# Crossed attentions: units and scores ahead of the weighted products in each block of TensorE's loop

## The chip, the cores and the metric

The kernel is one program on one core of a Trainium2 chip. The time is the device time of one execution in microseconds (us), from three runs. Engines are called by their names in the profile: PE is TensorE (PEld its weight loads), ACT ScalarE, DVE VectorE, POOL GpSimd, SP the queue that issues most DMAs. They run side by side, each takes its own instructions in the order in which they are written, and they wait for one another by semaphores.

## The reference

Four layers over a sequence x of 2048 tokens of width 256, with a context ctx of 1601 rows of width 256. Each layer adds its result to x. Cut to the third layer, in which the change lies, and the fourth, whose work is mixed into the same loop:

```python
# layer 3: two attentions, crossed, then a gate
Q_char = norm(x) @ Wq_c.T + bq_c;  K_sub = ctx @ Wk_s.T + bk_s;  V_sub = ctx @ Wv_s.T + bv_s
char2sub = softmax(Q_char @ K_sub.T / 16) @ V_sub            # 2048 queries, 1601 keys
Q_sub = ctx @ Wq_s.T + bq_s; K_char = norm(x) @ Wk_c.T + bk_c; V_char = norm(x) @ Wv_c.T + bv_c
sub2char = softmax(Q_sub @ K_char.T / 16) @ V_char           # 1601 queries, 2048 keys
sub2char = interp_linear(sub2char, 2048)                     # 1601 rows stretched to 2048
gate = sigmoid(concat(char2sub, sub2char) @ Wg.T + bg)
x = x + gate * char2sub + (1 - gate) * sub2char
# layer 4: softmax gate over 8 experts, p > 0.3 counted, two products by expert weights
```

## The kernel before

Everything is in fp32 accuracy: each operand of a product is kept as a high and a low part, and a product is three matmuls (high by high, high by low, low by high; `mm3`, L43 to L45, and L2142 to L2144 in the weighted products). The first two layers end near 540 us of the profiled span. What follows is `cross_phase`.

**Blocks.** The work of the two attentions is cut into 112 score blocks, n = 0 to 111. A block is two key tiles of 128 by the queries of one group (one key tile where a group has three tiles of queries, and in the last block of a group of the second attention). Groups in order:

- groups 0 to 4 (blocks 0 to 39, eight each) and group 5 (blocks 40 to 55, three query tiles): the rows of the context as queries, the tokens as keys;
- groups 6 to 13 (blocks 56 to 111, seven each; b = 0 to 6 is a block's place in its group): the tokens as queries, the context as keys. The last block of these groups, b = 6, has one key tile only.

**A block's way.** PE: `score(n)`, called S(n) here, into one of two PSUM banks. ACT: `evacuate(n)` copies it out (L2418). DVE: `maximum(n)` (L2814, L2817). When a group is complete: PE `max_turn` (L2117), DVE `tops` (L2827), ACT `spread_max` (L2428), PE `spread_turn` (L2124). Then DVE `subtract` (L2838), ACT `exponent` (L2433) and `high` (L2440), DVE `low` (L2843), and PE `weighted(n)`, called W(n): it multiplies the exponents by the values and adds into one PSUM bank per query tile. `high(n + 2)` waits for W(n - 1), since the buffer `pt` has three places. When W(n) closes a group, DVE does `finish` for each query tile (L2854 reciprocal, L2868 product). W(n + 1), which opens the next group, waits for that.

**The loop.** PE, ACT and DVE each have an order written by hand. PE's loop runs over n = 0 to 100; S(m) of blocks further ahead (some 4 to 13) stand in `behind[n]`: one in most blocks, two in blocks 27, 30, 31, 50, 65, three in blocks 32 to 34 and 58, none in blocks 35 to 42 and a few more. Blocks 37 to 53 also hold the `later_unit` calls, which make the keys (k), values (v) and one bias column (t) of the second attention; a unit waits until DVE has finished the unit two before it. Behind the loop the last eleven W, and what belongs to them, are written out.

**Work of earlier groups.** In groups 6 to 13 the loop also carries, for the token tiles u and v = u + 1 whose group has just been finished: `turn` (L2178, transposes, b = 0 and 3), and in `closing_step` `interpolate` (L2167, L2168), `gate`, `x_turn` (L2203), `first_products` and `second_product`. The place that matters later is b = 6: `closing_step` calls `first_products(u)` there, which waits for DVE's `x_split(u)` (L2873). In DVE's loop, block n begins:

```python
                        if closes(n):
                            finish(group_of[n], 0)
                        early_step(b, u, v)          # b == 6: x_split(u)
                        if closes(n):
                            for t in range(1, GROUPS[group_of[n]][1]):
                                finish(group_of[n], t)
```

and `finish(g, 0)` waits for `summed`, which W(n) raises behind the matmuls of its first query tile. Blocks of b = 6 with a u are 69, 76, 83, 90 and 97 in the loop.

Names in the profile: `wide` and `bank` are PSUM, `expert_w` holds weights, keys and other operands in turn, `XT` tokens, `CT` context, `Fx`, `X` and `sraw` the places of the score blocks.

Of the kernel before, what the change touches and what calls it, by code (L numbers as in the profile page):

```python
# [40 lines left out]
def mm3(pe, out, wh, wl, xh, xl, first, last):  # L41

    pe.matmul(out, wh, xh, start=first, stop=False)  # L43
    pe.matmul(out, wh, xl, start=False, stop=False)  # L44
    return pe.matmul(out, wl, xh, start=False, stop=last)  # L45


def build(nc, A, out):
    top = ExitStack()
    with top:  # L50
# [1677 lines left out]
        def cross_phase(raw, raw_loaded, folded_dram, fw_hi, fw_lo, K_hi, K_lo, scores_f, kept_s, kept_c):  # L1728
# [16 lines left out]
            def in_cross(g):  # L1745
                return g >= SG

            def chunk(g, t):
                return TAIL if g == SG - 1 and t == 2 else P

            def width(g):
                return sum(chunk(g, t) for t in range(GROUPS[g][1]))
# [13 lines left out]
            def keys_of(n):  # L1766
                g = group_of[n]
                k = (n - first[g]) * per_block(g)
                return range(k, min(k + per_block(g), keys_in(g)))

            def closes(n):
                return n + 1 == first[group_of[n] + 1]

            def opens(n):
                return n == first[group_of[n]]
# [3 lines left out]
            behind = [[] for _ in range(NBLK)]  # L1779
# [13 lines left out]
            def max_step(g):  # L1793
                return -1 if g == 0 else scored_at[first[g + 1] - 1] + 1

            def spread_step(g):
                return -1 if g == 0 else max_step(g) + 1
# [15 lines left out]
            with ExitStack() as ctx:  # L1813
# [35 lines left out]
                def v_hi(k):  # L1849
                    return V_hi[:, k * (D + 2):(k + 1) * (D + 2)]  # L1850

                def v_lo(k):
                    return V_lo[:, k * D:(k + 1) * D]
# [137 lines left out]
                def unit_bank(u):  # L1991
                    return banks[u % 3] if u < NU else banks[u % 2]
# [4 lines left out]
                def units_behind(n):  # L1997

                    return [(UNIT_AT[kind, j], kind, j) for at, kind, j in AHEAD if first[SG - 1] + at == n]

                def post(n):

                    g = group_of[n]
                    q, b = g - SG, n - first[g]
                    return (b, 2 * q - 2, 2 * q - 1) if q >= 0 else (-1, -9, -9)

                def real(i):
                    return 0 <= i < NT
# [33 lines left out]
                def _(pe):  # L2042
# [27 lines left out]
                    def later_unit(u, kind, j):  # L2070
                        bank = unit_bank(u)
                        pe.wait_ge(unit_low, u - 1)
                        if kind == "k":
                            b, h = KS[j]
                            if j == 0:
                                pe.wait_ge(fold_kept_low, 1)
                            x = slice(b * 512, b * 512 + ks_width[b])
                            for c in range(DC):
                                m = mm3(pe, bank[:, 0:ks_width[b]], wk[0][:, c, h * P:(h + 1) * P], wk[1][:, c, h * P:(h + 1) * P],
                                        CT_hi[:, c, x], CT_lo[:, c, x], c == 0, c == DC - 1)  # L2080
                        elif kind == "t":
                            for k in EARLY:
                                x, o = slice(k * P, (k + 1) * P), 2 * (k - EARLY[0])
                                for c in range(DC):
                                    m = mm3(pe, bank[:, o:o + 2], CT_hi[:, c, x], CT_lo[:, c, x], wv[0][:, c, D:D + 2],
                                            wv[1][:, c, D:D + 2], k == EARLY[0] and c == 0, k == EARLY[-1] and c == DC - 1)
                        else:
                            x = slice(j * P, (j + 1) * P)
                            for c in range(DC):
                                m = mm3(pe, bank[:, 0:D + 2], CT_hi[:, c, x], CT_lo[:, c, x], wv[0][:, c, :], wv[1][:, c, :],  # L2090
                                        c == 0, c == DC - 1)
                        m.then_inc(unit_done, 1)

                    def score(n):
                        g = group_of[n]
                        w, x = width(g), slice(GROUPS[g][0] * P, GROUPS[g][0] * P + width(g))
                        q_hi, q_lo = (XT_hi, XT_lo) if in_cross(g) else (CT_hi, CT_lo)
                        if n >= 2:
                            pe.wait_ge(evacuated, n - 1)
                        if in_cross(g):  # L2100
                            pe.wait_ge(unit_low, UNIT_AT["k", min(NKS - 1, 1 + 2 * ((n - NSB) // 2))] + 1)
                        else:
                            pe.wait_ge(unit_low, 6 if n < 6 else 16)
                        for j, k in enumerate(keys_of(n)):
                            y = slice(k * P, (k + 1) * P)
                            for c in range(DC):
                                m = mm3(pe, score_bank[n % 2][:, j * w:(j + 1) * w], K_hi[:, c, y], K_lo[:, c, y], q_hi[:, c, x], q_lo[:, c, x],
                                        j == 0 and c == 0, k == keys_of(n)[-1] and c == DC - 1)
                        m.then_inc(scored, 1)
# [17 lines left out]
                    def weighted(n):  # L2127
                        g = group_of[n]
                        w = width(g)
                        pe.wait_ge(low_done, n + 1)  # L2130
                        if n == 0:
                            pe.wait_ge(unit_low, NU)
                        elif g == SG:
                            pe.wait_ge(unit_low, UNIT_AT["v", keys_of(n)[-1]] + 1)
                        hi, lo = pt[:, n % 3, 0, :], pt[:, n % 3, 1, :]
                        for t in range(GROUPS[g][1]):
                            if opens(n) and g:
                                pe.wait_ge(finished, tiles_before[g - 1] + min(t + 1, GROUPS[g - 1][1]))
                            dst = weighted_bank[t][0:chunk(g, t), :]
                            for j, k in enumerate(keys_of(n)):  # L2140
                                x = slice(j * w + t * P, j * w + t * P + chunk(g, t))
                                pe.matmul(dst[:, 0:D + 2], hi[:, x], v_hi(k), start=opens(n) and j == 0, stop=False)  # L2142
                                pe.matmul(dst[:, 0:D], hi[:, x], v_lo(k), start=False, stop=False)  # L2143
                                m = pe.matmul(dst[:, 0:D + 2], lo[:, x], v_hi(k), start=False, stop=closes(n) and k == keys_of(n)[-1])  # L2144
                            if closes(n) and t + 1 < GROUPS[g][1]:
                                m.then_inc(summed, 1)
                        m.then_inc(weighted_done, 1)
# [23 lines left out]
                    def turn(i):  # L2171
                        pe.wait_ge(finished, NC + i + 1)
                        pe.wait_ge(copied, i + 1)
                        if 0 < i < 13:
                            pe.wait_ge(biased, i)
                        for t, src in enumerate((c2s, inter)):
                            for c in range(DC):
                                m = pe.transpose(jb(i)[:, t * D + c * P:t * D + (c + 1) * P], src[:, i % 2, c * P:(c + 1) * P],  # L2178
                                                 ident[:, :])
                        m.then_inc(turned, 1)  # L2180
# [90 lines left out]
                    score(12)  # L2271
                    for n in range(END_AT):
                        b, u, v = post(n)
                        weighted(n)
                        if b == 0 and real(u):
                            turn(u)
                        if b == 3 and real(v):
                            turn(v)
                        for k in units_behind(n):
                            later_unit(*k)  # L2280
                        for m in behind[n]:
                            score(m)
                        closing_step(b, u, v)
                        for g in range(1, NG):
                            if max_step(g) == n:
                                max_turn(g)
                            if spread_step(g) == n:
                                spread_turn(g)
# [1330 lines left out]
```

## Time and profile before

| | us |
|---|---|
| median of 3 runs | 969.83 (968.83 to 970.75) |
| the profiled execution | 969.94 |
| its span, first to last instruction | 968.1 |
| PE busy in the span | 929.1 (96%) |
| DVE busy | 731.4 (76%) |
| ACT busy | 584.9 (60%) |
| mean granted clock of PE | 0.994 |

The span is 1.84 us shorter than the execution's time. Matmuls are pipelined: each shows some 0.28 us but the next one starts 0.12 us after it, so lengths of stretches of PE's work are taken from start to start, not from the durations.

### The profile page before, as it was taken

What the parts mean: (1) busy time and instruction counts of PE and PEld (TensorE: products, weight loads), DVE (VectorE), ACT (ScalarE), POOL (GpSimd) and SP (SyncE); (2) the same over time, 40 slices, a digit from 0 to 9 for tenths busy, and PEclk for the clock granted to TensorE, in tenths of its full rate; (3) what the DMA queues carried; (4) which work ended last, traced back from release to release, by engine and by line L of the source; (5) the groups of instructions that cost most, each with busy time, mean ns of one, the idle gap of its engine ahead of it and who ended that gap; (6) DMA issues with size and microseconds to landing.
All of it is one profiled execution on the core that took longest, in us unless ns stands there. A gap on an engine that the chain in (4) does not pass through costs nothing. (4 is left out here: it accounts for less than half of the span.)

```text
span 968.1 us, 19310 instructions
## 1 busy us (share of the span) xinstructions
PE 929.1 (96%) x6934; PEld 876.1 (90%) x6934; DVE 731.4 (76%) x1711; ACT 584.9 (60%) x1248; POOL 352.6 (36%) x506
## 2 busy tenths in 40 slices
PE   9999999899999999999989999999999999999996
PEld 8899998678889999998778799999999999999995
DVE  6677777669577888885557666777657878998997
ACT  6346666433367777775244576666657766667653
POOL 5514545616324444432563200000000846545552
PEclk9999999999999999999999999999999999999999
DMA  8200000021278888881421200000010000000101
GB/s 248 88 1 1 1 2 1 1 87 66 71 254 253 273 265 260 261 259 40 134 59 37 88 1 1 1 1 2 1 44 19 7 1 13 23 23 23 34 13 34
DMA packets 50948, 72.38 MB, mean 75 GB/s; under 512 B 5488, under 2 KB 33776, under 8 KB 50864
## 3 DMA queue, kind: packets, MB, share of 16 engines
q1 hardware_dynamic: 45152, 55.81, 18.3%
q0 software_dynamic: 5024, 14.42, 4.5%
q8 instruction: 50, 0.82, 0.4%
q10 hardware_dynamic: 688, 1.05, 0.3%
q14 instruction: 34, 0.28, 0.1%
HBM read 59.34 MB, written 11.93 MB: 74 GB/s over the span
## 5 line engine op out<-in xcount | busy, mean ns | idle before, releaser
L2142 PE MATMUL wide<-V_hi,pt 128*128 128x258 f32 x400 | 116.3, 291 | 0.1
L2144 PE MATMUL wide<-V_hi,pt 128*128 128x258 f32 x400 | 113.4, 283 | 0.0
L2143 PE MATMUL wide<-V_lo,pt 128*128 128x256 f32 x400 | 113.0, 283 | 0.0
L2698 POOL TENSOR_SCALAR V_hi<-rows 128x256 fp32r<-128x256 f32 (+1 forms) x9 | 10.8, 1196 | 203.5 <-PE bank L2144 202.7
L2143 PEld LDWEIGHTS wide<-V_lo,pt 128*128 128x128 f32 x400 | 76.4, 191 | 0.2
L2142 PEld LDWEIGHTS wide<-V_hi,pt 128*128 128x128 f32 x400 | 75.9, 190 | 0.6 <-issue 0.2
L2144 PEld LDWEIGHTS wide<-V_hi,pt 128*128 128x128 f32 x400 | 76.2, 190 | 0.0
L43 PE MATMUL bank<-rx_hi,expert_w_hi 128*128 128x256 f32 x256 | 73.5, 287 | 1.5 <-PEq L1100 1.4
L45 PE MATMUL bank<-rx_hi,expert_w_lo 128*128 128x256 f32 x256 | 71.5, 279 | 0.0
L44 PE MATMUL bank<-rx_lo,expert_w_hi 128*128 128x256 f32 x256 | 71.5, 279 | 0.0
L503 POOL DMA_INDIRECT rxr<-token_rows,lists x39 | 56.8, 1456 | 29.1 <-issue 15.4
L43 PE MATMUL wide<-XT_hi,expert_w_hi 128*128 128x256 f32 (+1 forms) x216 | 63.0, 292 | 0.0
L45 PE MATMUL wide<-XT_hi,expert_w_lo 128*128 128x256 f32 (+1 forms) x216 | 61.6, 285 | 0.0
L44 PE MATMUL wide<-XT_lo,expert_w_hi 128*128 128x256 f32 (+1 forms) x216 | 61.5, 285 | 0.0
L514 DVE TENSOR_TENSOR expert_w_lo<-sraw,expert_w_hi 128x1024 fp32r<-128x1024 f32 x39 | 47.3, 1222 | 15.5 <-ACT expert_w_hi L510 15.4
L1541 DVE TENSOR_TENSOR a0pt<-bank,a0pt 128x512 fp32r<-128x512 f32 x64 | 37.4, 584 | 28.0 <-ACT a0pt L1405 27.6
L1298 PE MATMUL bank<-a0pt,expert_w_hi 128*128 128x256 f32 x208 | 56.2, 300 | 1.4 <-issue 1.3
L43 PE MATMUL wide<-CT_hi,expert_w_hi 128*128 128x256 f32 (+1 forms) x192 | 55.3, 288 | 1.0 <-DVE XT_lo L2763 1.0
L43 PE MATMUL bank<-XT_hi,expert_w_hi 128*128 128x512 f32 x136 | 54.7, 402 | 1.6 <-PEq L1212 0.6
L45 PE MATMUL wide<-CT_hi,expert_w_lo 128*128 128x256 f32 (+1 forms) x192 | 55.1, 287 | 0.0
L44 PE MATMUL wide<-CT_lo,expert_w_hi 128*128 128x256 f32 (+1 forms) x192 | 55.0, 287 | 0.0
L44 PE MATMUL bank<-XT_lo,expert_w_hi 128*128 128x512 f32 x136 | 53.9, 397 | 0.0
(539 smaller groups left out, 3598.7 us busy)
## 6 DMA issues: line engine op xcount, KB each, us to landing
sraw<-w1T SPq DMA_DIRECT2D x14, 512.0 KB, 4.8
sraw<-w3T SPq DMA_DIRECT2D x14, 512.0 KB, 5.2
sraw<-w2T SPq DMA_DIRECT2D x14, 512.0 KB, 5.0
raw_even<-w1T SPq DMA_DIRECT2D x11, 512.0 KB, 4.7
raw_even<-w3T SPq DMA_DIRECT2D x11, 512.0 KB, 5.1
raw_even<-w2T SPq DMA_DIRECT2D x11, 512.0 KB, 5.5
routed_results<-rys POOLq DMA_DIRECT2D x15, 256.0 KB, 4.5
X<-x SPq DMA_DIRECT2D x4, 512.0 KB, 6.5
```

The lines of the kernel that those rows point to most:

```text
L43: pe.matmul(out, wh, xh, start=first, stop=False)
L44: pe.matmul(out, wh, xl, start=False, stop=False)
L45: return pe.matmul(out, wl, xh, start=False, stop=last)
L503: pool.indirect_dma_start(xr[:, j % 2, t, :], None, rows_in[:, :], bass.IndirectOffsetOnAxis(ap=lists[:, q:q + 1], axis=0))\
L514: dve.tensor_tensor(w_lo[:, par, piece(k)], raws[par][:, piece(k)], w_hi[:, par, piece(k)].bitcast(F32), ALU.subtract).then_inc(split_done ...
L1298: pe.matmul(ob[:, 0:2 * P], V_hi[:, k, :], both, start=k == 0, stop=False)
L1541: dve.tensor_tensor(weights(g, 1), transposed(g), weights(g, 0).bitcast(F32), ALU.subtract).then_inc(tlo, 1)
L2142: pe.matmul(dst[:, 0:D + 2], hi[:, x], v_hi(k), start=opens(n) and j == 0, stop=False)
L2143: pe.matmul(dst[:, 0:D], hi[:, x], v_lo(k), start=False, stop=False)
L2144: m = pe.matmul(dst[:, 0:D + 2], lo[:, x], v_hi(k), start=False, stop=closes(n) and k == keys_of(n)[-1])
L2698: pool.tensor_scalar(tent(i)[:, 0:n * P], d, 1.0, 0.0, ALU.add, ALU.max).then_inc(tent_done, 1)
```

## The change

In each block of PE's loop, the units and the scores of the blocks ahead are issued first, and W(n) with the turns behind them. The closing steps, `max_turn` and `spread_turn` stay at the end of the block. Nothing is added or taken away, and the other engines' orders are as they were.

```diff
                     for n in range(END_AT):
                         b, u, v = post(n)
+                        for k in units_behind(n):
+                            later_unit(*k)
+                        for m in behind[n]:
+                            score(m)
                         weighted(n)
                         if b == 0 and real(u):
                             turn(u)
                         if b == 3 and real(v):
                             turn(v)
-                        for k in units_behind(n):
-                            later_unit(*k)
-                        for m in behind[n]:
-                            score(m)
                         closing_step(b, u, v)
                         for g in range(1, NG):
                             if max_step(g) == n:
                                 max_turn(g)
```

## Rows read from the trace of the kernel before

**Rows 1.** The page, busy time: engine, us, share of the span, instructions.
```profile
PE 929.1 (96%) x6934; PEld 876.1 (90%) x6934; DVE 731.4 (76%) x1711; ACT 584.9 (60%) x1248; POOL 352.6 (36%) x506
```

**Rows 2.** Windows: stretch, length, busy us (instructions) by engine, PEclk, DMA, GB/s.
```profile
585.00:680.00 95.00, 95.00 (x787) 94.98 (x786) 69.84 (x129) 64.55 (x142) 0.00 (x0) 1.00 0.01 1
...
700.00:720.00 20.00, 19.07 (x143) 17.80 (x142) 11.34 (x29) 9.74 (x23) 0.00 (x0) 1.00 0.17 54
...
822.00:850.00 28.00, 28.00 (x239) 28.00 (x238) 24.56 (x66) 19.31 (x49) 13.68 (x20) 1.00 0.06 20
```

**Rows 3.** PE's waits from 585 to 916 us: total, times, longest.
```profile
PE bank L43 <- DVE expert_w_lo L2794: 0.9, 1, 0.9
...
PE bank L43 <- DVE XT_lo L2873: 0.3, 1, 0.3
```

**Rows 4.** Timeline of PE from block 76: W(76), score, first_products, W(77), turn.
```profile
822.19 0.28 PE L2142 MATMUL wide<-V_hi,pt 128*128 128x258 f32 x1
...
822.91 0.28 PE L43 MATMUL wide<-XT_hi,expert_w_hi 128*128 128x256 f32 x1
...
824.34 0.28 PE L43 MATMUL bank<-expert_w_hi,XT_hi 128*128 128x264 f32 x1
...
825.08 0.28 PE L2142 MATMUL wide<-V_hi,pt 128*128 128x258 f32 x1
...
826.50 0.38 PE L2178 MATMUL bank<-ident,sraw 128*128 128x128 f32 x2
```

**Rows 5.** Timeline of DVE, block 76: finish(g, 0), x_split.
```profile
822.75 0.17 DVE L2854 RECIPROCAL inverse_sum<-wide 128x1 f32<-128x1 f32 x1 [0.33 <-PE wide L2144]
822.96 0.48 DVE L2868 SCALAR_TENSOR_TENSOR sraw<-wide,inverse_sum,rows 128x256 f32<-128x256 f32 x1
823.36 0.41 DVE L2873 TENSOR_TENSOR XT_lo<-bank,XT_hi 128x256 fp32r<-128x256 f32 x1
```

**Rows 6.** Timelines of DVE and PE, block 69: x_split, score's last matmul, first_products.
```profile
796.89 0.41 DVE L2873 TENSOR_TENSOR XT_lo<-bank,XT_hi 128x256 fp32r<-128x256 f32 x1
...
796.90 0.28 PE L45 MATMUL wide<-XT_hi,expert_w_lo 128*128 128x256 f32 x1
797.45 0.36 PE L43 MATMUL bank<-expert_w_hi,XT_hi 128*128 128x264 f32 x1 [0.27 <-DVE XT_lo L2873]
```

**Rows 7.** Timelines of DVE and PE, block 94 (b = 3): x_split and first_products.
```profile
892.87 0.42 DVE L2873 TENSOR_TENSOR XT_lo<-bank,XT_hi 128x256 fp32r<-128x256 f32 x1 [1.03 <-ACT XT_hi L2452]
...
893.60 0.29 PE L43 MATMUL bank<-expert_w_hi,XT_hi 128*128 128x264 f32 x1
```

**Rows 8.** Timeline of PE, block 100, the last of the loop: max_turn.
```profile
916.37 0.44 PE L2117 MATMUL bank<-ident,rows 128*128 128x128 f32 x2 [0.51 <-DVE rows L2821]
```

**Rows 9.** Timelines of DVE and PE, blocks 77 and 78: gate_low(4), gate(4).
```profile
828.79 0.69 DVE L2878 TENSOR_TENSOR expert_w_lo<-bank,expert_w_hi 128x512 fp32r<-128x512 f32 x1
...
831.23 0.28 PE L43 MATMUL bank<-expert_w_hi 128*128 128x256 f32 x1
```

**Rows 10.** Timeline of PE, block 51: a unit's last matmul, max_turn.
```profile
739.06 0.28 PE L45 MATMUL bank<-expert_w_hi,CT_lo 128*128 128x258 f32 x1
739.87 0.44 PE L2117 MATMUL bank<-ident,rows 128*128 128x128 f32 x2 [0.52 <-DVE rows L2821]
```

**Rows 11.** Timeline of PE, blocks 42 and 44: units that wait for a unit.
```profile
709.21 0.39 PE L43 MATMUL bank<-expert_w_hi,CT_hi 128*128 128x258 f32 x1 [0.86 <-DVE expert_w_lo L2794]
...
716.23 0.28 PE L45 MATMUL bank<-expert_w_hi,CT_lo 128*128 128x258 f32 x1
716.58 0.27 PE L43 MATMUL bank<-expert_w_hi,CT_hi 128*128 128x2 f32 x1
```

**Rows 12.** Window, and timeline of PE: W(0) and the score behind it.
```profile
580.50:584.50 4.00, 4.00 (x23) 4.00 (x22) 2.58 (x5) 2.73 (x6) 0.00 (x0) 0.57 0.02 4
...
581.91 0.42 PE L2142 MATMUL wide<-V_hi,pt 128*128 128x258 f32 x1
...
584.42 0.28 PE L43 MATMUL wide<-CT_hi,expert_w_hi 128*128 128x256 f32 x1
```

## The prediction

> **What bounds the kernel now.** I read the page first: PE is busy 96% of the span, and no other engine comes near it [rows 1]. Then the windows of the stretch that the change touches: from 585 to 680 us PE is busy 95.00 of 95.00 us at full clock, and around block 76, 28.00 of 28.00 [rows 2]. Then PE's waits: from 585 to 916 us, nearly the whole loop, there are four lines, which come to 2.0 us [rows 3]. So PE, in the order in which it is given its work, sets the time of the loop. A new order of the same matmuls is worth what it takes from those 2.0 us, less what it adds in waits of its own. The second thing to see is DVE: around block 76 it is busy 24.56 of 28.00 us [rows 2], and it takes its work in order. What it hands to PE late is the danger.
>
> **What moves.** Lengths first, from start to start. W with two key tiles, twelve matmuls, takes 826.50 - 825.08 = 1.42 us; W(76), which has one key tile, 822.91 - 822.19 = 0.72; a score of twelve matmuls 824.34 - 822.91 = 1.43 [rows 4]. No instruction is added and none taken away, no DMA is issued by this loop, and the queues of SP and POOL are not passed. In a stretch where each block has one score, S and W only take turns: S W S W becomes W S W S shifted by one place. The way from W(n - 1) over `high(n + 2)` and `low(n + 2)` to W(n + 2) keeps three scores and two W as its cover, and W(n), `finish`, W(n + 1) keeps one score. Those cost nothing, hidden by the same 1.43 us of score as now. What does change is the place of W and S against the closing steps, which stay put at the end of the block: S comes one W earlier, W one S later. So I went through everything that is done at the end of a block and asked whether it hangs on the W of that same block.
>
> **The term that counts: first_products at b = 6.** It waits for DVE's `x_split(u)`, which stands in DVE's order behind `finish(g, 0)`, and that waits for W of this block. Now the score lies between W and first_products. Afterwards nothing does. The chain, from the first matmul of W(76) at 822.19 [rows 4]: DVE's reciprocal starts at 822.75, 0.56 later, as soon as the first query tile is summed (the row says that it waited for L2144); `x_split` ends at 823.36 + 0.41 = 823.77, another 1.02 [rows 5]. From the end of `x_split` to the first matmul that waits for it I take 0.15, from block 69, where the wait shows: 797.45 - (796.89 + 0.41) [rows 6]. Together 1.73 us behind the first matmul of W. Now PE gets there after 0.72 + 1.43 = 2.15 us, so nothing is seen. Afterwards it gets there after 0.72 us and stands still for 1.73 - 0.72 = 1.01 us. The other places of this kind are blocks 83, 90 and 97: 4 x 1.01 = 4.04 us. In block 69 PE already waits: the last matmul of the score starts at 796.90, so PE would be free at 797.02, and first_products start at 797.45 [rows 6], 0.43 later. There I charge 1.01 - 0.43 = 0.58. Nothing that I can see gives this back, since PE has no other gaps in the loop. Bounds of one such wait: 0, if DVE were done by itself, and 1.02 + 0.56 + 0.15 = 1.73, if none of W covered it.
>
> At this place the row shows 0.15 us between DVE's end and PE's first matmul [rows 6]. The Trainium skill, page "TensorE: Matmul & The Clock Gate", section "What happens when you issue a matmul", says that PE can pull a weight load ahead of matmuls in flight, while the matmuls stay in order. By that the load for first_products might be over when the wait ends, and five waits would be at most 5 x 0.15 = 0.75 us shorter and the sum below 4.1 us; by the row they are not.
>
> **What the late W does next.** DVE's chain from the reciprocal of b = 6 starts one score, 1.43 us, later, while PE is 1.01 later: DVE loses 0.42 against PE. Its next idle time, 1.03 us ahead of `x_split` at b = 3 [rows 7], is no reserve: it waits for ACT there, whose `spread_max` waits for DVE's own `tops`. There `x_split` ends at 892.87 + 0.42 = 893.29, plus 0.15 is 893.44, against first_products at 893.60 [rows 7]: 0.16 to spare in block 94, so 0.42 - 0.16 = 0.26 us there. Blocks 80 and 87 are alike; I take them to have more to spare, and if they have not, it is 0.52 us more, which the range holds. At the loop's end `max_turn` already waits 0.51 us for DVE [rows 8], so the full 0.42 is added there, and what is behind it moves along. Sum: 0.68.
>
> **Moves that I cost at nothing.** The turn of tile u comes later against `gate(u)`: gate_low(4) on DVE ends at 828.79 + 0.69 = 829.48, plus 1.43 is 830.91, and gate(4) stands at 831.23 + 1.01 = 832.24 [rows 9], 1.3 us to spare; without it each late us would be paid five times. The turns at b = 3 feed a gate one block later with second_product as cover as well. Three scores in one block want the bank of the first again: the second score covers ACT's copy of the first, as it does now.
>
> **What the early score gives, and the units.** In block 51 `max_turn` waits for DVE to have folded the scores of block 50: 739.87 - (739.06 + 0.12) = 0.69 us [rows 10]. Those scores now come ahead of W(50), so I take the whole 0.69 off. In block 42 a unit waits for another of the same block, with one unit between; that stays, 0.86 [rows 11]. In block 44 the bias unit starts at 716.58 where PE is free at 716.35: 0.23 of waiting with W(44) ahead as cover [rows 11]. W(44) now comes behind, but the DVE work ahead of it starts earlier too; between 0 and the 0.86 of block 42 I take +0.2, near the row itself.
>
> **The sum.** 4.04 + 0.58 + 0.68 - 0.69 + 0.2 = 4.81 us. Profiled execution 969.94 + 4.81 = 974.75. It lies 0.11 above the median of the runs, 969.83, so the forecast of the median is 974.7 us. A measurement of this kernel can tell about 0.2%, 1.9 us, from no change.
>
> **Rivals.**
>
> *A, as above, slower at 974.7.* Own range 973.0 to 976.5. For it: the reciprocal's row names W as what it waited for. Chance 0.62.
>
> *B, faster.* The scores ahead feed ACT and DVE 1.42 us earlier, so the waits now there vanish and the one at b = 6 does not come. Price: 2.0 us [rows 3] and 0.51 [rows 8], so 967.3. It decides if the chain from W's first matmul to first_products is under about 0.72 + 2.5 / 5 = 1.2 us. Against it: the rows add to 1.73. Chance 0.07.
>
> *C, no change.* The waits come, but DVE's earlier start elsewhere, or a shorter tail behind the loop, takes back two thirds: 969.8 + 4.8 / 3 = 971.4 at the most, 970.5 as a middle. For it: behind the loop PE waits for others. Against it: rows 8, where that wait is DVE's, which is later too. Chance 0.13, of which 0.02 end above 0.2%.
>
> *D, clearly slower.* In blocks 45 to 49 ACT's copy of a value unit waits for W of the same block, and everything behind it on ACT waits with it: copies of scores, then PE's next scores. Now the W is done before the unit; afterwards ACT stands until W has run. If each of five blocks pays what block 42 pays, 0.86 [rows 11], it is +4.3, so 979.0. It decides where a block holds less than a unit, a score and a W to cover it. Against it: those blocks do hold two or three of them. Chance 0.13.
>
> *E, the clock.* Around W(0) the granted clock is 0.57 over 4 us, partly at the lower level of 1.2 GHz, with PE busy throughout; W(0) takes 584.42 - 581.91 = 2.51 us in place of 1.42 [rows 12]. If each of the five new waits brought one such W, it would be 5 x 1.09 = 5.5 us more: 980.2. Against it: the wait of 0.86 in block 42 lies in a window at full clock [rows 2, 11]. The same page of the Trainium skill, section "HAM oscillation", says that gaps between bursts of matmuls send the clock back to half; by this trace a gap of that length does not. Chance 0.05.
>
> **Chances and range.** Slower by over 0.2%: A, D, E and the rest of C, 0.82; within: 0.11; faster: B, 0.07. Range: B and the lower half of C may stay out, as may E and half of D, so 970.4 to 978.5. It holds A whole, and a single fall of the clock more or less (1.1 us).
>
> **What would show it.** In the trace of the changed kernel PE waits at L43 for `XT_lo` of L2873 four times more, 1.0 us by start times, at b = 6 of each group; DVE's reciprocal there waits longer for L2144 than 0.33. `max_turn` of block 51 has no wait, that of block 100 some 0.9. From 585 to 680 us nothing changes. The prediction is wrong if first_products start right behind W, if PE waits for `unit_low` in blocks 45 to 49, or if the clock falls behind the new waits.

## The result, and the profile after

The changed kernel takes 979.35 us in the median of 4 runs (977.61 to 983.15); the kernel before took 969.33 beside it (968.49 to 970.75). The ratio is 1.0108, interval 1.0091 to 1.0126: slower by about 10 us, twice the 4.8 us that I had forecast, and outside my range. The profiled execution of the changed kernel took 977.99 us, its span 976.2, 8.1 us longer than the span before.

The page, busy time, as in [rows 1]:

```profile
PE 930.6 (95%) x6934; PEld 875.6 (90%) x6934; DVE 732.3 (75%) x1711; ACT 585.4 (60%) x1248; POOL 352.7 (36%) x506
```

The work is the same; the time is waiting. PE's waits from 585 to 925 us, as in [rows 3] (what PE is about to write and the result that it waits for; then us in total, times, longest):

```profile
PE bank L43 <- DVE XT_lo L2873: 3.9, 5, 0.8
PE wide L43 <- ACT Fx L2418: 3.8, 2, 2.1
PE bank L43 <- DVE expert_w_lo L2794: 1.1, 2, 0.9
PE bank L2117 <- DVE rows L2821: 0.7, 1, 0.7
PE bank L2124 <- ACT rows L2428: 0.3, 1, 0.3
PE bank L43 <- DVE expert_w_lo L2878: 0.2, 1, 0.2
```

The first line is the one that I forecast. The second, scores that wait for ACT to copy an earlier score out of its bank, is new and was not in my sum.

**The forecast wait.** Timelines of PE and DVE in the changed kernel, block 76, as in [rows 4, 5]:

```profile
827.06 0.28 PE L2142 MATMUL wide<-V_hi,pt 128*128 128x258 f32 x1
...
828.69 0.39 PE L43 MATMUL bank<-expert_w_hi,XT_hi 128*128 128x264 f32 x1 [0.75 <-DVE XT_lo L2873]
...
827.61 0.17 DVE L2854 RECIPROCAL inverse_sum<-wide 128x1 f32<-128x1 f32 x1 [1.24 <-PE wide L2144]
...
828.22 0.41 DVE L2873 TENSOR_TENSOR XT_lo<-bank,XT_hi 128x256 fp32r<-128x256 f32 x1
```

First W's first matmul, then first_products; then DVE's two steps between them. From W to first_products it is 828.69 - 827.06 = 1.63 us where W fills 0.72: 0.91 of waiting, with the chain that I had drawn.

**The first wait that I had not forecast: block 32.** Timelines of PE, ACT and DVE:

```profile
674.03 0.31 PE L43 MATMUL wide<-CT_hi,expert_w_hi 128*128 128x322 f32 x1
...
676.33 0.42 PE L43 MATMUL wide<-CT_hi,expert_w_hi 128*128 128x322 f32 x1 [1.69 <-ACT Fx L2418]
...
675.22 0.63 ACT L2433 ACTIVATE sraw<-sraw 128x512 f32<-128x512 f32 x1 [1.63 <-DVE sraw L2838]
675.76 0.93 ACT L2418 ACTIVATE Fx<-wide,t_s 128x322 f32<-128x322 f32 x2
...
672.19 0.17 DVE L2854 RECIPROCAL inverse_sum<-wide 128x1 f32<-128x1 f32 x1 [3.27 <-PE wide L2144]
...
674.51 0.68 DVE L2838 TENSOR_TENSOR sraw<-sraw,bank 128x512 f32<-128x512 f32 x1
```

Read from the bottom: W(31), the last of its group, now comes behind block 31's scores, so DVE starts `finish` late (3.27 us of idle time ahead of the reciprocal), then does two maxima and `subtract`; ACT's exponent stands in its queue ahead of the copy and waits 1.63 us for that `subtract`; the copy (675.76) waits behind the exponent, and the third score of block 32 behind the copy.

**The second: block 50.** Timelines of ACT, DVE and PE:

```profile
730.85 0.39 ACT L2394 ACTIVATE V_hi<-bank 128x256 fp32r<-128x256 f32 x1 [1.35 <-PE bank L2144]
731.93 0.84 ACT L2418 ACTIVATE Fx<-wide,t_c 128x256 f32<-128x256 f32 x2 [0.70 <-DVE t_c L2802]
732.66 0.63 ACT L2593 ACTIVATE expert_w_hi<-sraw 128x512 fp32r<-128x512 f32 x1
...
738.40 0.84 ACT L2418 ACTIVATE Fx<-wide,t_c 128x256 f32<-128x256 f32 x2 [1.89 <-DVE t_c L2802]
...
733.32 0.69 DVE L3070 TENSOR_TENSOR expert_w_lo<-sraw,expert_w_hi 128x512 fp32r<-128x512 f32 x1 [1.51 <-ACT expert_w_hi L2593]
...
738.07 0.21 DVE L2802 TENSOR_SCALAR t_c<-bank,kept_c 128x1 f32<-128x1 f32 x1
...
739.29 0.39 PE L43 MATMUL wide<-XT_hi,expert_w_hi 128*128 128x256 f32 x1 [2.11 <-ACT Fx L2418]
```

ACT's copy of a value unit waits for W of the block (L2144). The column `t_c`, the copy of block 47's score, a late weight on ACT and then on DVE, two more units and the next copy follow one another, until the last score of block 50 starts 2.11 us late.

**max_turn**, blocks 51 and 100, as in [rows 10, 8]. The first has no wait any more, the second 0.66 in place of 0.51:

```profile
742.97 0.38 PE L2117 MATMUL bank<-ident,rows 128*128 128x128 f32 x2
...
924.37 0.44 PE L2117 MATMUL bank<-ident,rows 128*128 128x128 f32 x2 [0.66 <-DVE rows L2821]
```

**The clock.** Windows of the changed kernel, as in [rows 2]: the place of [rows 12], and the score and W behind the bias unit of block 44:

```profile
580.50:584.50 4.00, 4.00 (x36) 4.00 (x35) 2.57 (x6) 3.85 (x9) 0.00 (x0) 1.00 0.02 4
717.50:721.50 4.00, 4.00 (x22) 4.00 (x22) 0.31 (x2) 1.10 (x3) 0.00 (x0) 0.57 0.00 0
```

The fall that the kernel before had near 581 us is not there; another stands near 718. The second one stands in the profile of only_b6 too (below), which leaves block 44 in the old order, and the first in that of copy_first, which has the new order throughout; so neither place needs the change.

**Where the time went.** The starts of `max_turn` on PE's timeline cut the loop into stretches. The table gives how much longer each is than in the kernel before (where the stretch from 35 to 51 is 50.91 us long and the others 23 to 27). The runs other than the changed kernel are those of the next section. The last row takes off, in the stretch from block 35 to 51, what the fall of the clock near 718 costs there: 3.26 - 1.73 = 1.53 us by the changed kernel and split_first, which have the same order in that stretch, the one with the fall and the other without (b6_back loses more there, see the end; since its order in that stretch is the changed kernel's, its last cell repeats that one and is not measured).

| stretch, from max_turn to max_turn | changed | b6_back | only_b6 | copy_first | split_first | v4750_back | best_two |
|---|---|---|---|---|---|---|---|
| block 27 to 35 | +2.36 | +2.36 | 0.00 | -0.01 | +2.36 | +2.38 | -0.01 |
| 35 to 51 | +3.26 | +6.32 | +1.53 | +3.23 | +1.73 | +1.82 | +2.21 |
| 51 to 59 | -0.55 | -0.54 | 0.00 | -0.54 | -0.53 | -0.48 | -0.54 |
| 59 to 66 | +0.38 | 0.00 | +0.70 | +0.38 | +0.40 | +0.39 | -0.01 |
| 66 to 72 | +0.57 | -0.01 | +0.57 | +0.56 | -0.58 | +0.56 | -0.01 |
| 72 to 79 | +0.93 | -0.06 | +1.01 | +0.98 | +0.58 | +0.96 | -0.06 |
| 79 to 86 | +0.97 | -0.03 | +1.00 | +0.96 | +0.89 | +0.96 | -0.04 |
| 86 to 93 | +0.91 | -0.08 | +1.00 | +0.91 | +1.25 | +0.91 | -0.09 |
| 93 to 100 | +1.69 | +0.67 | +1.71 | +1.70 | +1.75 | +1.68 | -0.04 |
| 35 to 51 without the fall | +1.73 | +1.73 | 0.0 | +1.70 | +1.73 | +0.3 | +0.7 |

The column of the changed kernel, with the last row in place of the second, comes to 8.99 us. That is the price of the change at the same clock, and it has three parts: 2.36 around block 32, 1.73 - 0.55 = 1.18 around block 50 (a loss and two gains), 5.45 from block 59 on.

### The profile page after: what moved, and what is told of

Read it like the earlier page. It is cut to its first block and busy times, and to the rows that moved or that the text cites. A ratio compares the mean times of both kernels' runs of the same rounds, so it can differ in the third digit from the quotient of the medians.

```text
span 976.2 us, 19310 instructions
## 1 busy us (share of the span) xinstructions
PE 930.6 (95%) x6934; PEld 875.6 (90%) x6934; DVE 732.3 (75%) x1711; ACT 585.4 (60%) x1248; POOL 352.7 (36%) x506
## 5 line engine op out<-in xcount | busy, mean ns | idle before, releaser
L2142 PE MATMUL wide<-V_hi,pt 128*128 128x258 f32 x400 | 113.9, 285 | 0.0
L2144 PE MATMUL wide<-V_hi,pt 128*128 128x258 f32 x400 | 113.0, 283 | 0.0
L2144 PEld LDWEIGHTS wide<-V_hi,pt 128*128 128x128 f32 x400 | 75.7, 189 | 0.0
```

## The experiments

In most of them single blocks go back to the old order. The edit is the same each time, and only the condition changes:

```diff
-                        for k in units_behind(n):
-                            later_unit(*k)
-                        for m in behind[n]:
-                            score(m)
+                        ahead = not (b == 6)
+                        if ahead:
+                            for k in units_behind(n):
+                                later_unit(*k)
+                            for m in behind[n]:
+                                score(m)
                         weighted(n)
...
+                        if not ahead:
+                            for k in units_behind(n):
+                                later_unit(*k)
+                            for m in behind[n]:
+                                score(m)
```

Times are medians; the ratio is to the kernel before, run on the same chip. The edit moves the lines behind it down by 7, so L2418 is L2425 in these runs and L2873 is L2880 (in DVE's part of copy_first and mended by 10).

**b6_back** (the edit above): the old order at b = 6 alone.

> The changed order everywhere but in the blocks of b = 6 (each group's last block in the second attention), which have the old one. Theory W (three places of waiting): the five waits of first_products, 0.75 to 0.85 us each by the profile's count and 0.91 to 1.0 by start times, go; the waits of 1.7 us in block 32 and 2.1 us in block 50 stay. 979.4 - 4.6 - 0.3 at the loop's end = 974.5 us. Rival C (the clock): what costs is the stretches at half clock that new waits bring about; undoing one place then gives more or less than its waits, and the runs differ among each other by the granted clock: anything from 972 to 979.

973.11 us, ratio 1.0033 (1.0017 to 1.0050). Its waits in the stretch of the loop:

```profile
PE wide L43 <- ACT Fx L2425: 3.8, 2, 2.1
...
PE bank L43 <- DVE XT_lo L2880: 0.3, 1, 0.3
```

The five waits are gone but for that of block 69, which stood there before, and the stretches from 59 to 93 are back at the old length. The last one is not: 0.67 us stay. I had laid those to b = 6 (see b06_back).

**b31_back** (`ahead = n not in range(31, 35)`).

> The changed order everywhere but in blocks 31 to 34, which have the old one. Theory W: PE's wait of 1.7 us for ACT's copy in block 32 goes, and the shorter ones of the same kind in blocks 33 and 34: 979.4 - 2.4 = 977.0 us; the waits at b = 6 and in block 50 stay as they are. Rival C: no wait of 2 us is left before 700 us, so that the clock falls less often as well: 975 to 977.

977.24 us, ratio 1.0068 (1.0043 to 1.0092); of the two waits for ACT that of 2.1 us is left.

**b49_back** (`ahead = n != 49`): my first guess at block 50.

> The changed order everywhere but in block 49, which has the old one: W(49), then the value unit, then the score. Theory W: the wait of 2.1 us in block 50 hangs on ACT's copy of the value unit of block 49, which waits for W(49); with W(49) ahead of the unit again it goes, all of it: 979.4 - 2.4 = 977.0 us. Rival V: the wait comes from the whole row of value units, each of which now waits for the W of its own block on ACT (blocks 45 to 49); with one block put back it moves or halves: 978 to 979.4.

978.02 us, ratio 1.0082 (1.0055 to 1.0108), with both waits for ACT as they were, 3.8 us in all. A miss: the weighted product of block 49 is not what that score waits for.

**three_back** (b = 6, blocks 31 to 34 and 49 in the old order).

> The changed order everywhere but in the blocks of b = 6, in 31 to 34 and in 49. Theory W: nothing is left of the loss; what stays of the change is the wait of max_turn in block 51, which goes, and small gaps around the first blocks of the second attention: 969.3 - 0.5 = 968.8 us, from 968.0 to 970.0. Rival C: some 1 to 3 us slower than before, where the clock falls in places in which it did not.

971.31 us, ratio 1.0024 (1.0003 to 1.0044). The wait at block 50 (2.13 us) and the 0.66 at the end stay.

**b47_back** (`ahead = n != 47`): the next guess, by the row of ACT's value unit.

> The changed order everywhere but in block 47, which has the old one: W(47), then the value unit, then the score. Block 49 put back had left the wait of 2.1 us in block 50 as it was. Theory V2: the wait is the end of a chain that begins in block 47: ACT's copy of the value unit waits for W(47), DVE's bias column waits for that copy, the copy of the score of block 47 waits for the column, and behind it on ACT stands the copy of a late weight, from which DVE goes on without a gap to the column of block 49. With W(47) ahead of unit and score again the wait goes: at equal clock 2.4 us less than the changed kernel. Rival V3: all value units of blocks 45 to 49 push together; one block put back takes less than 1 us off.

976.78 us, ratio 1.0075 (1.0054 to 1.0096). The wait falls from 2.11 to 1.00 us: half of the cause.

**copy_first**: the changed kernel, with another order on ACT in blocks 32 to 34.

```diff
                         early_step(b, u, v)
+                        if n in (32, 33, 34):
+                            for m in behind[n][0:1]:
+                                evacuate(m)
                         for m in range(n, n + 6):
                             if exp_end[n] <= m < exp_end[n + 1]:
                                 exponent(m)
...
-                        for m in behind[n]:
+                        for m in behind[n][1 if n in (32, 33, 34) else 0:]:
                             evacuate(m)
```

> The changed kernel with one thing else: in blocks 32, 33 and 34 ACT copies the first of the three scores ahead of the exponents of the block. Theory W: the third score waits because that copy stands behind an exponent which waits for DVE's subtract, and that for finish behind W(31); with the copy ahead the 1.7 us wait and the two short ones go: 2.1 us less at equal clock, as when blocks 31 to 34 were put back. Rival: the copy itself waits for its place in memory to come free (low of block 31): nothing changes.

976.57 us, ratio 1.0063 (1.0047 to 1.0080). PE's order is that of the changed kernel, W(31) is as late, and the 2.36 us are gone. Timeline of ACT in block 32: the copy (L2425) no longer waits for the exponent (L2440), which still waits for DVE's `subtract`, now at nobody's cost:

```profile
675.64 0.53 ACT L2425 ACTIVATE Fx<-wide,t_s 128x322 f32<-128x322 f32 x1 [1.79 <-PE wide L45]
...
677.07 0.63 ACT L2440 ACTIVATE sraw<-sraw 128x512 f32<-128x512 f32 x1 [0.38 <-DVE sraw L2848]
```

So it is the copy's place in the queue, not the late W in itself, that costs the time.

**split_first**: the changed kernel, with another order on DVE at b = 6, `x_split` ahead of `finish`.

```diff
+                        if b == 6:
+                            early_step(b, u, v)
                         if closes(n):
                             finish(group_of[n], 0)
-                        early_step(b, u, v)
+                        if b != 6:
+                            early_step(b, u, v)
```

> The changed kernel with one thing else: at b = 6 DVE does x_split ahead of the first finish instead of behind it. PE's order is the changed one. Theory W: first_products then wait no more, and the time falls by what putting the order back at b = 6 took off, some 5 us at equal clock (5.3 measured). Rival: DVE is so full there that the finish comes later by the 0.41 us of x_split and W of the next group's first block waits for it: 2 us less of the gain.

976.33 us, ratio 1.0072 (1.0054 to 1.0091). The waits for `XT_lo` are gone, and these have come:

```profile
PE bank L2117 <- DVE rows L2828: 2.1, 4, 0.7
...
PE bank L2203 <- ACT sraw L2485: 1.1, 1, 1.1
```

They are max_turn of blocks 79, 86, 93 and 100 and a turn ahead of the last of them. From block 59 on the loss is 4.29 us in place of 5.45. The wait that is taken away comes back 13 us later, from 825 to 838 us in the group of block 76: `finish` still starts as late as W, DVE's timeline from 826 to 838 us has no wait in which to catch up, and its next result for PE, the fold ahead of `max_turn`, is late instead.

**mended**: split_first, copy_first and b47_back together.

> The changed order with all three mends: x_split ahead of finish at b = 6, the first copy ahead of the exponents in blocks 32 to 34, and block 47 in the old order. Theory W with V2: the losses are gone and the gains of the scores ahead stay (max_turn of block 51, 0.7 us, first_products of block 69, 0.4): at equal clock 1 to 1.5 us under the kernel before, some 968.3 against 969.6. Rival C: the clock falls oftener in this order, and the runs lie 1 us above at the median.

975.10 us, ratio 1.0061 (1.0042 to 1.0081), far from what I expected. Its stretches say why: block 27 to 35 is -0.02, but 35 to 51 is +0.69, and those from 59 on sum to 4.25, which is split_first again.

**only_b6** (`ahead = b == 6`): the one part that I had forecast, alone. (The expectation names block 49 among them by a slip; b = 6 is 62, 69, 76, 83, 90 and 97.)

> The change at b = 6 alone (blocks 49, 62, 69, 76, 83, 90, 97), all other blocks in the old order. Theory: five waits for XT_lo of 0.7 to 0.9 us and nothing at blocks 32 and 50; 4.5 to 5.3 us above the kernel before, near 974.5. Rival (the waits at b = 6 need the whole order shifted): under 2 us.

977.03 us, ratio 1.0075 (1.0053 to 1.0098), 6.6 us above the kernel before and so more than expected. Its waits, and one line of PE's timeline:

```profile
PE bank L43 <- DVE XT_lo L2880: 3.9, 5, 0.9
PE bank L2117 <- DVE rows L2828: 1.2, 2, 0.7
...
771.80 0.36 PE L2142 MATMUL wide<-V_hi,pt 128*128 128x258 f32 x1 [0.51 <-DVE sraw L2875]
```

Five waits as forecast, none for ACT, and 0.70 + 0.57 + 3.01 + 1.71 = 5.99 us in the table from block 59 on. The 0.70 among them belongs to this mixture of orders: W(63) follows right on W(62) here and waits 0.51 for `finish` (the last line); in the changed kernel a score lies between the two.

**b06_back** (`ahead = not (b == 6 or (b == 0 and n > 60))`), one execution.

> The changed kernel with the old order at b = 6 and, from block 63 on, at b = 0. With b = 6 alone put back, the stretch from max_turn of block 93 to max_turn of block 100 still is 0.67 us longer than before, though my forecast laid that loss to b = 6. Theory: the turn of a tile at b = 0 stands one score later, so ScalarE's high half of the gate's input comes later, and DVE's gate_low waits 0.30 us for it in front of the last fold; with b = 0 back that wait goes and 0.27 to 0.35 us of the 0.67 stays (the wait for XT_lo at b = 3 of block 94). Rival (the loss hangs on the one b = 3 block): all 0.6 to 0.7 stays.

971.36 us. The stretch from block 93 to 100 is -0.05 against the kernel before: all of the 0.67 has gone, more than expected. DVE's gate_low ahead of the last fold, first in b6_back, then in b06_back:

```profile
917.02 0.69 DVE L2885 TENSOR_TENSOR expert_w_lo<-bank,expert_w_hi 128x512 fp32r<-128x512 f32 x1 [0.30 <-ACT expert_w_hi L2472]
```

```profile
910.81 0.68 DVE L2885 TENSOR_TENSOR expert_w_lo<-bank,expert_w_hi 128x512 fp32r<-128x512 f32 x1
```

The turn that feeds the gate came one score later, ACT's half of the gate's input with it, and DVE waited. Beside only_b6, which has the same loss at the end with b = 0 in the old order, this shows two causes of which either one is enough. In b6_back the 0.67 lies at two places: first_products of block 94 start 0.20 us late, with 0.11 more ahead of their second matmul, and the last x_turn and `max_turn` start 0.22 and 0.15 later than before. DVE's wait of 0.30 is ahead of the second place; how the turn at b = 0 delays the first I did not trace.

**v48_back** (`ahead = n not in (47, 48)`). The stretch that its expectation has from block 44 to 51 begins at block 35; the same holds for v4749_back.

> The changed kernel with blocks 47 and 48 alone in the old order (weighted products first). Putting back block 47 alone cut PE's wait at the second score of block 50 from 2.11 to 1.00 us; the row of ScalarE there then shows the next value unit's copy waiting 1.27 us for a weighted product. Theory (each value unit's copy waits for the weighted product of its own block, and the copies of scores queue behind it): with both blocks back that wait falls to 0.3 or less and the stretch between max_turn of block 44 and that of block 51 ends about 1.9 us earlier than in the changed kernel at full clock. Rival (the late weight on DVE, 1.22 us, sets it by itself): 0.7 us or more stays. Everything else as in the changed kernel, waits for XT_lo and for Fx in block 32 included; time about 2 us under it, near 977.

978.81 us, ratio 1.0097 (1.0071 to 1.0123); the wait is 1.09 us, as with block 47 alone. Block 48 has no part in it.

**best** (old order at b = 6, in 31 to 34, 47, 48 and from 94 on).

> The new order where it costs nothing and the old one where a wait showed: old at b = 6, in blocks 31 to 34, 47, 48 and from 94 on; new elsewhere. Theory: none of the added waits is left and the earlier scores around block 51 keep their gain of about 0.95 us, so 0.8 to 1.5 us below the kernel before at the same granted clock, near 968.7, about what the spread of the clock can hide. Rival (taking blocks back one by one only moves the waits, as the reordering of DVE's work did): at or above the kernel before.

970.35 us, ratio 0.9997 (0.9983 to 1.0011). As the kernel before; 1.0 us of the wait at block 50 is left. The stretch from block 93 to 100 is 0.30 longer than before, about what first_products of block 94 lose in b6_back: b = 0 is in the new order here, and the old one from 94 on takes only the second part of the 0.67 away.

**v4749_back** (`ahead = n not in (47, 49)`), one execution.

> The changed kernel with blocks 47 and 49 in the old order. Theory: the copy of the value unit of key tile 7 waits for the weighted product of block 47, that of key tile 9 for the one of block 49, and the copies of the scores queue behind both; either link alone is enough for a wait of 1.0 us or more, both back leave 0.2 or less, and the stretch from max_turn of block 44 to that of block 51 is then about 0.4 us shorter than in the kernel before at full clock. Rival (another link, DVE's late weight of 1.22 us): 0.7 to 1.0 us stays as with blocks 47 and 48.

980.21 us; the wait is 1.02 us. The theory of two links is wrong. What the rows give in its place, the start of block 47's score and the last score of block 50 on PE's timeline, first here, then in the kernel before (with the matmul ahead of it):

```profile
732.21 0.28 PE L43 MATMUL wide<-XT_hi,expert_w_hi 128*128 128x256 f32 x1
...
741.25 0.38 PE L43 MATMUL wide<-XT_hi,expert_w_hi 128*128 128x256 f32 x1 [1.02 <-ACT Fx L2425]
```

```profile
727.60 0.28 PE L43 MATMUL wide<-XT_hi,expert_w_hi 128*128 128x256 f32 x1
...
736.36 0.28 PE L45 MATMUL wide<-XT_hi,expert_w_lo 128*128 128x256 f32 x1
736.56 0.39 PE L43 MATMUL wide<-XT_hi,expert_w_hi 128*128 128x256 f32 x1
```

From the one to the other the chain over ACT and DVE takes 741.25 - 732.21 = 9.04 us here and 736.56 - 727.60 = 8.96 in the kernel before. There PE had (736.36 + 0.12) - 727.60 = 8.88 us of work over it: the score was 0.08 us late already, and there was no room to spare. The new order takes W(50), 1.07 us, out from under it, whatever blocks 47 to 49 do, and the late value unit of block 47 starts the chain later as well.

**v4750_back** (`ahead = n not in (47, 50)`), one execution, to test that.

> The changed kernel with blocks 47 and 50 in the old order. Theory: block 47 starts the chain over ScalarE and DVE 1.1 us earlier, block 50's weighted product comes back under it as 1.07 us of cover: the wait at the last score of block 50 falls from 2.11 to 0.2 us or less, though block 49 is left in the new order. The wait of max_turn in block 51 (0.5 to 0.7 us), which the new order had taken off, comes back, since the scores of block 50 stand behind its weighted product again. Rival (something else sets the rest): 0.7 to 1.0 us stays at block 50.

974.85 us. PE's timeline, the last score of block 50 and max_turn of block 51:

```profile
736.47 0.39 PE L43 MATMUL wide<-XT_hi,expert_w_hi 128*128 128x256 f32 x1
...
739.78 0.44 PE L2117 MATMUL bank<-ident,rows 128*128 128x128 f32 x2 [0.53 <-DVE rows L2828]
```

The score follows at 736.47 on one at 736.00, 0.12 us later than the usual 0.35 (0.08 in the kernel before): the wait of 2.11 is gone, with block 49 in the new order, and max_turn waits 0.53 again. As the theory has it.

**best_two** (old order at b = 6, from 63 on at b = 0, in 31 to 34, 47 and 49).

> Old order at b = 6, from block 63 on at b = 0, in blocks 31 to 34, 47 and 49; new order elsewhere. Theory: no added wait is left, block 51's max_turn and the blocks behind it keep their gain of about 0.95 us, the rest is 0.1 to 0.2: 1.0 to 1.3 us below the kernel before at the same granted clock, 968.9 where before has 970.0, a ratio of 0.9988 that the spread of the runs may hide. Rival: the gain around block 51 came out of the wait at block 50 and goes with it: as before, within 0.3 us.

969.14 us, ratio 0.9995 (0.9982 to 1.0009): no difference that can be measured. The gain of 0.55 behind block 51 is there and the 1.02 us of waiting at block 50 eats it. No version beat the kernel before.

## Why the prediction was wrong, by its own steps

**What held.** The direction, the place and the chain of the term that counts. first_products wait at b = 6 of blocks 69 to 97, 0.91 us four times where I had 1.01, and block 69's stretch grows by 0.57 where I had 0.58. From the end of `x_split` to the first matmul it is now 828.69 - (828.22 + 0.41) = 0.06 us and not the 0.15 of [rows 6]; that is the 0.10 a wait (in block 69 it is still 800.93 - (800.37 + 0.41) = 0.15). The time of the stretch does not gain by it, since the second matmul follows late. Timelines of PEld and PE, block 76:

```profile
828.68 0.19 PEld L43 LDWEIGHTS bank<-expert_w_hi,XT_hi 128*128 128x128 f32 x1 [0.95 <-DVE XT_lo L2873]
...
828.91 0.28 PE L44 MATMUL bank<-expert_w_lo,XT_hi 128*128 128x264 f32 x1
```

It starts 828.91 - 828.69 = 0.22 us behind the first where 0.12 is usual. By the table, changed kernel less b6_back, the wait costs 0.99, 1.00, 0.99 and 1.02 us in the four stretches from 72 to 100, and 0.58 in that of block 69: the forecast sizes. The Trainium skill, page "TensorE: Matmul & The Clock Gate", section "What happens when you issue a matmul", says that PE can pull a weight load ahead of matmuls in flight. The trace shows none of it at this place: the load waited for `XT_lo` too and started 0.05 us behind the end of `x_split` (828.63).

**The step that failed** is the one that I costed at nothing: "Three scores in one block want the bank of the first again: the second score covers ACT's copy of the first, as it does now." It compared the copy's length with its cover and not the copy's place in ACT's queue. In blocks 32 to 34 an exponent stands ahead of the copy, and the exponent hangs, over `subtract` and `finish` on DVE, on a W that now comes later. That is 2.36 us; b31_back and copy_first show it from both sides. It breaks a sign that I had named, "From 585 to 680 us nothing changes": the wait stands at 676.33.

**The same kind of step failed at block 50**, where rival D had the mechanism and I had written against it that those blocks hold two or three works to cover W. They do, and the other blocks cost PE nothing; at one place the cover was used up already (8.88 us of work over a chain of 8.96). It costs 2.11 us. D was mis-sized both ways: one place, not five, but 2.11 there and not 0.86.

**The gains.** I had -0.69 at block 51 and +0.20 at the bias unit, -0.49 together. Found: 2.19 - 1.02 - 1.53 = -0.36 in v4749_back's stretch from 35 to 51, its wait at block 50 and the fall taken off, and -0.54 in the next: -0.90 together. The first agrees with b47_back, whose profile has no fall: 0.66 - 1.00 = -0.34.

**The loop's end** came out at 0.67 us, where I had 0.68, and still my account of it is only half of the truth: b6_back takes the late chain away and the 0.67 stays, by way of the turn at b = 0, a move that I had costed at nothing with 1.3 us to spare [rows 9]; even the two places are those of the forecast, block 94 and the last `max_turn`. By my own route alone it comes to 1.71 - 1.00 = 0.71 (only_b6). The two lie side by side and are paid once. A number that fits was no proof of its reason.

**The sum again** (969.94 + 4.81 - 0.11 is 974.64, where I wrote 974.7): 4.81 forecast; minus 0.04 at first_products (0.58 + 0.99 + 1.00 + 0.99 + 1.02 = 4.58, where I had 4.62), minus 0.01 at the loop's end, minus 0.41 in the gains, minus 0.18 of small gains from block 66 to 93 (b6_back's column), plus 2.36 and 2.11, plus 0.38 in the stretch of block 62, where I had nothing. That is 9.02; the table has 8.99. The 0.38 is b = 6 again (0.00 with b6_back), and PE's timeline shows the late result, a gate in block 64 that waits for DVE's gate_low:

```profile
780.00 0.28 PE L2144 MATMUL wide<-V_hi,pt 128*128 128x258 f32 x1
780.46 0.36 PE L43 MATMUL bank<-expert_w_hi 128*128 128x256 f32 x1 [0.18 <-DVE expert_w_lo L2878]
```

It starts 0.46 us behind the last matmul of W where 0.12 is usual, 0.34 late.

**The clock** (rival E) had no part in the profile of the changed kernel. PE stands still for 1.69, 2.11 and five times 0.8 us, and the granted clock in the windows from 676 to 682, 739 to 745 and 828 to 832 us is 1.00. In two other profiles a fall does come right behind such waits. Windows of b6_back, behind the wait of 2.11 us that ends at 742.04, and of mended, behind waits of 1.09 and 0.66 us that end at 918.61 and 919.68:

```profile
742.00:746.00 4.00, 3.96 (x20) 3.96 (x21) 3.03 (x7) 2.48 (x8) 0.00 (x0) 0.57 0.00 0
```

```profile
920.00:924.00 4.00, 4.00 (x24) 4.00 (x22) 3.01 (x6) 1.97 (x5) 3.33 (x5) 0.57 0.10 33
```

The wait of 2.1 us stands without a fall behind it in seven profiles (the changed kernel, b31_back, b49_back, three_back, copy_first, split_first, b06_back). So whether such waits make a fall likelier stays open. The same page of the Trainium skill says, in section "HAM oscillation", that idle gaps between bursts, when they are long enough, send the clock down; whether these two falls are of that kind no run here shows. That the median lies 10.0 us above and not 9 goes with the runs: the clock, averaged over an execution, was 0.990 to 0.995 in the 4 runs of the changed kernel. Over all runs of all these kernels a mean clock lower by 0.001 goes with 0.83 us more (straight lines of one slope through the kernels, scatter 0.9 us), and at the same clock the two kernels stand 8.9 us apart. The rest of the 10 us, about 1 us, is clock, and could be such falls or chance.

## What to carry to other kernels

When two steps on one engine change places, ask for each result that comes later not only who waits for it but what stands behind that waiting instruction in its engine's queue: the costs that I missed were copies that needed nothing late and stood behind something that did. "As it does now" is a statement about slack; take it from the rows as a length of work over a length of chain (here 8.88 over 8.96) before a step is costed at nothing. And if the engine that is late has no free time, reordering its work moves the wait; only the cause put back takes it away.

## What the runs showed of the hardware that was not expected

The granted clock falls at two places of this loop, near 581 and near 718 us, in some profiles and not in others, whichever the order: to 0.57 over 4 us, partly at the lower of the two levels, 1.2 GHz, which costs some 1.5 us. The profile of the kernel before has the first fall, that of the changed kernel the second, best_two's both and split_first's none. PE was busy throughout; ahead of both places it runs 18 matmuls of two columns each (from 578.04 us in the kernel before, from 715.52 in the changed one). In b6_back's profile the fall near 718 lasted longer, and with the second one behind the wait at block 50 (shown above) it cost 6.32 - 1.73 = 4.6 us:

```profile
718.00:725.50 7.50, 7.50 (x39) 7.50 (x39) 1.75 (x4) 2.15 (x6) 0.00 (x0) 0.54 0.00 0
```

The same 18 matmuls run in split_first too, with no fall behind them. What decides whether it comes stays open.
